# Matmuls into an unread PSUM bank between the last transposed weight tiles

**Profiler page.** One profiled execution on the slowest core, in us unless ns is written; L12 is line 12 of the kernel. 1 busy time (PEld: TensorE's weight loads), 2 busy tenths in 40 slices (PEclk: granted clock), 3 DMA queues, 4 the chain that ended last, 5 costly groups with the idle time before them and its releaser, 6 DMA issues.

```text
span 613.9 us, 8642 instructions; the slowest of 8 cores (610.8 to 613.9 us)
## 1 busy us (share of the span) xinstructions
PE 538.2 (88%) x3008; PEld 262.0 (43%) x3008; DVE 489.9 (80%) x539; ACT 376.9 (61%) x336; POOL 62.6 (10%) x88
## 2 busy tenths in 40 slices
PE   0227385599999999999999999999999999999995
PEld 0026253444444444444444444444444444444442
DVE  0578897678888888888888888888888888888855
ACT  0277766866666666666666666666666666666621
POOL 3011110001111111111111111111111111111100
PEclk9999677689999999999999999999999999999999
DMA  8838496236565565566567566565566566543414
GB/s 250 238 137 219 154 289 230 69 78 141 173 176 167 175 170 171 172 170 169 173 176 171 167 172 176 167 177 168 175 177 168 170 176 171 171 157 104 104 68 138
DMA packets 81052, 102.41 MB, mean 167 GB/s; under 512 B 70322, under 2 KB 70386, under 8 KB 70898
## 3 DMA queue, kind: packets, MB, share of 16 engines
q1 hardware_dynamic: 71600, 51.39, 35.2%
q0 software_dynamic: 6992, 49.82, 22.1%
q10 hardware_dynamic: 2418, 0.66, 0.5%
HBM read 52.05 MB, written 33.55 MB: 139 GB/s over the span
## 4 chain that ended last, share of the span: by engine, by line
PE 81%; DVE 10%; issue 3%; DMA 3%; ACT 2%; DVEq 0%; ACTq 0%
PE ffnps L530 71%; DVE wstat L331 4%; PE zps L519 4%; DMA wcrS<-Wcr 3%; PE zps L508 3%; PE tps L496 2%; DVE wT L348 1%; DVE stats L353 1%; DVE wq L342 1%; ACT zs L245 1%; DVE y L389 0%; ACT y L292 0%; ACT wq L205 0%; ACT wT L210 0%; DVE wstat L334 0%
## 5 line engine op out<-in xcount | busy, mean ns | idle before, releaser
L530 PE MATMUL ffnps<-wT,xT 128*128 128x512 f16 x2016 | 449.4, 381 | 0.0
L530 PEld LDWEIGHTS ffnps<-wT,xT 128*128 128x128 f16 x2016 | 195.8, 98 | 235.9 <-issue 5.1
L245 ACT ACTIVATE zs<-zps,stats 128x1024 f16<-128x1024 f32 x64 | 67.8, 1110 | 165.5 <-PE zps L519 165.5
L389 DVE SCALAR_TENSOR_TENSOR y<-ffnps,stats,brep 128x1024 f16<-128x1024 f32 x63 | 80.7, 1281 | 15.6 <-PE ffnps L530 15.5
L353 DVE TENSOR_REDUCE stats<-q 128x1 f32<-128x2048 f32 x32 | 72.9, 2278 | 8.9 <-ACT q L223 8.9
L410 DVE TENSOR_TENSOR ub<-zs,ub 128x2048 f32<-128x2048 f16 x31 | 71.1, 2293 | 3.6 <-DVE zs L407 0.5
L223 ACT ACTIVATE q<-ub,stats 128x2048 f32<-128x2048 f32 x32 | 64.1, 2004 | 3.0
L230 ACT ACTIVATE xn<-v,stats 128x2048 f16<-128x2048 f16 x32 | 63.6, 1987 | 0.0
L220 ACT ACTIVATE q<-ub 128x2048 f32<-128x2048 f32 x32 | 61.0, 1906 | 0.1
L496 PE MATMUL tps<-ident,wq 128*128 128x128 f16 x256 | 27.2, 292 | 37.4 <-DVE wq L342 37.1
L251 ACT ACTIVATE y<-y 128x2048 f16<-128x2048 f16 x31 | 59.1, 1908 | 0.0
(11 more groups left out here) (70 smaller groups left out, 228.4 us busy)
## 6 DMA issues: line engine op xcount, KB each, us to landing
ub<-u SPq DMA_DIRECT2D x32, 1024.0 KB, 7.9
out<-ub POOLq DMA_DIRECT2D x31, 1024.0 KB, 4.2
stg<-Wff POOLq DMA_DIRECT2D x16, 1024.0 KB, 7.0
wbrS<-Wbr ACTq DMA_DIRECT2D x1, 512.0 KB, 26.8
wcm<-Wcm POOLq DMA_DIRECT2D x2, 256.0 KB, 17.5
xT<-v SPq DMA_TRANSPOSE x32, 4.8
out<-ub SPq DMA_DIRECT2D x1, 512.0 KB, 3.6
out<-ub SPq DMA_DIRECT2D x2, 256.0 KB, 3.1
```

Of the source, the lines that this page charges most:

```text
L245: scalar.activation(out=zs[:, c % 2, h * 1024:(h + 1) * 1024], in_=zps[:, h * 1024:(h + 1) * 1024], func=ACT.Identity, scale=st(c, XS)).th ...
L389: vector.scalar_tensor_tensor(out=y16[:, c % 2, h * 1024:(h + 1) * 1024], in0=ffnps[:, h * 1024:(h + 1) * 1024], scalar=st(c, XS), in1=bre ...
L530: mm = tensor.matmul(ffnps[:, og * 512:(og + 1) * 512], xT[:, c % NX, t, :], wT[:, t, og * 512:(og + 1) * 512], start=(t == 0), stop=(t == ...
```

**Starting point.**

| what | value |
|---|---|
| time, median of 3 runs | 616.18 us (615.75 to 618.18) |
| the profiled execution's own time | 615.55 us |
| its span, slowest core | 613.9 us (cores 610.8 to 613.9) |
| TensorE busy | 538.2 us (88%) |
| VectorE busy | 489.9 us (80%) |
| ScalarE busy | 376.9 us (61%) |
| granted TensorE clock, mean by core | 0.940 to 0.962 |

**Reference program.**

```python
x = L0_attn_u
xn = _layernorm(x, axis=-1)
# s: low rank path
state = xn @ W_b_rank @ W_b_state
state = _apply_butterfly(state, A_factors)
s = state @ W_c_rank @ W_c_model + D_vec * xn
# ffn: weight and activations quantized by row to integers of -128..127
w_scale = max|weight| / 127;  w_q = round(weight / w_scale)
x_scale = max|xn| / 127;      x_q = round(xn / x_scale)
g = silu((x_q @ w_q.T) * x_scale * w_scale + bias)
x = x + s * g
```

**Change tried.** Behind each of the weight tiles 9 to 15, TensorE runs ten matmuls of 512 columns. Their weights are the identity, their moving operand is a part of `wT` that had been written by then, and they write the last bank of `ffnps`, which is not read before the second half of chunk 0 starts it anew.

```diff
             ffn(0, 0)
             for oc in range(9, NT):
                 wtile(oc)
+
+                for k in range(10):
+                    tensor.matmul(ffnps[:, 1536:2048], ident16[:], wT[:, k % 8, 0:512],
+                                  start=True, stop=True)
             tensor.wait_ge(wcm_ld, 32)
             tensor.wait_ge(d_we, NT)
             tensor.wait_ge(a_we, NT)
             z3(0)
             z2(1)
             ffn(0, 1)
```

**After the run.** Change in run time: -0.34%.

The changed kernel took 613.94 us in the median, against 615.57 us for the kernel before over as many runs (13 each). One run of the changed kernel fell into a slower state of the chip (717.6 us) and is left out of the ratio. That ratio is 0.9966 with a 95% interval of 0.9957 to 0.9975: faster by 0.34%, about 2.1 us (the two medians lie 1.6 us apart).

A forecast was written before the change was run, and what follows sets the result against it. VectorE was taken to set the pace at the tiles, and TensorE, never idle, from about 123 us on. 616.2 us less 1.3 us for the clock, nothing for the tiles, gave 614.9 us, range 612.8 to 617.4 us.

The forecast's parts named there:

- VectorE sets the pace between the tiles, and ten matmuls fit into the wait: Between weight tiles: VectorE's period is 4.01 us; tile and filler take 3.07 us at full clock, so they fit.
- The rival that ended slower: Clock falls between tiles on some core: tile and filler 6.2 us, last filler 4.3 us, about 623 us; slower 0.07.
- The faster tiles are worth nothing: At the weight tiles: the gain of 0.95 us each is off the path, except for the last; counted as nothing.
- The filler behind the last tile holds the next matmuls back: Behind the last tile: its filler holds the next matmuls until 118.9 instead of 118.39 us; about -0.3 to +0.4 us.
- Half of the clock's 2.6 us will survive, 1.3 us: First matmuls behind the tiles: 2.6 us to win if the clock survives the idle stretch; half counted, 1.3 us.

**Why the prediction was right in its direction and too small.**

The main cause: the change keeps TensorE's clock at its full level over the wait that follows the last weight tile, so that the first work behind it, 16 small matmuls and the 32 large ones of chunk 0's second half, takes 7.65 us (120.42 to 128.07 us on one core) instead of 10.13 us (122.19 to 132.32 us on the same core before). It took 7.65 us on seven of eight cores, against 9.30 to 10.13 us on all eight before. From there on TensorE is never idle, so what is won there arrives at the end. The time fell from 615.57 to 613.94 us, ratio 0.9966 (0.9957 to 0.9975), about 2.1 us. The prediction had 614.9 us, 1.3 us below the 616.2 us that three runs had given before; 0.6 us of its miss in the time is this starting value.

- **VectorE sets the pace between the tiles, and ten matmuls fit into the wait: right.** Tile and filler were put at 3.07 us and took 3.05 us; where VectorE sets the pace, from tile 12 to tile 14, the period stayed 4.01 us with 0.80 us of idle time left. The transposes of all seven tiles took 1.05 to 1.06 us on all eight cores, the time at full clock. The rival that ended slower, a clock that falls between the tiles so that tile and filler exceed the period, did not occur.
- **The faster tiles are worth nothing: right, and shown.** With the ten matmuls behind all tiles but the last, every one of these tiles ran at full clock and the kernel took as long as before (ratio 1.0000, 0.9991 to 1.0009).
- **The filler behind the last tile holds the next matmuls back: true in place, wrong as a judgment.** The prediction priced these ten matmuls as a delay alone, of -0.3 to +0.4 us, and did not ask which of the seventy the clock afterwards rests on. They are the ones that carry the gain: left alone, without the sixty others, they gave a ratio of 0.9967 (0.9955 to 0.9980). In the change their delay costs nothing, because ScalarE normalizes a chunk for 1.99 us before it evicts the result of the next four matmuls: the small matmuls that wait for this eviction began 35.3 us after the first matmul of chunk 0's first half, in the median of eight cores, against 35.5 us before. That step was argued correctly from ScalarE's order of work.
- **Half of the clock's 2.6 us will survive, 1.3 us: mis-sized.** The prediction feared the idle time that stays ahead of the small matmuls, near 2.4 us by its estimate and 2.14 to 2.15 us as measured. On seven of eight cores the clock survived it, the 32 matmuls took 7.08 us, and the way from the first matmul of chunk 0's first half to the last of its second half was 42.95 us in the median of the cores instead of 45.56, a gain of 2.6 us. On the eighth the clock fell behind the same idle time, the 32 took 8.77 us, and it was the slowest core of its execution. The metric goes by the slowest core and shows 2.1 us. Whether that core accounts for the rest is not shown: with its wait filled as well, all eight took 7.08 us, but the ratio, 0.9962 (0.9950 to 0.9974), can't be told from that of the change. Against it speaks that with the ten behind the last tile alone all eight took 7.08 us too, at a ratio of 0.9967. To count half was a guess with no row behind the share, and the range, 612.8 to 617.4 us, held anything from none of the 2.6 us to all of it.

What changed is the idle time between the last tile and the small matmuls. Before, two idle times, of 1.37 us and 2.77 us with 1.02 us of work between them, dropped the clock from 1.00 to 0.50 on six of eight cores (on the two others it was still at half); with the last filler only one of 2.15 us remains. That it is the idle time there, and nothing in the tiles, is shown from the other side too: with no matmul behind any tile and eight in the second of these waits, the tiles stayed as slow as before (1.86 us) and the ratio was 0.9962 (0.9949 to 0.9974).

The Trainium skill, "TensorE: Matmul & The Clock Gate", Part 1, says that the default state is throttled and that activity releases the throttle. This case agrees: the granted clock read 0.50 while TensorE transposed for 1.86 us in every 4.01 us, and 1.00 with all but 0.80 us of each wait filled. The same page of the Trainium skill, in "Wait — 56ns, not 53.3ns?", gives 215.7 ns for one matmul of 512 columns at the full clock; here 32 of them took 6.91 us, 0.216 us each.

Left open: why one core lost its clock behind an idle time of 2.14 us where seven kept it behind one of 2.14 to 2.15 us. The rows show that the clock differed, not why. One thing sets that core apart: its first half of chunk 0 took 7.88 us, 8.37 to 8.76 us on the seven others, so less of it had run at half clock. With the fillers behind all tiles but the last, too, the one core that kept its clock up to the small matmuls and lost it in the 32 was the one with the shortest first half (7.28 us against 8.33 to 8.70). Whether this earlier history decides was not tested.

**What to carry to other kernels.**

Work that only keeps TensorE's clock up pays where the path next runs on TensorE, here just behind the last weight tile; behind the tiles that another engine paced it earned nothing (ratio 0.9967 for ten matmuls behind the last tile, 1.0000 for sixty behind the six tiles ahead of it). So look for the last idle times ahead of the stretch that TensorE bounds, read the granted clock in the first two or three us behind them, and fill only those: ten matmuls did what seventy did. A filler ahead of a wait costs nothing as long as another engine's own work, not TensorE's result, sets when the wait ends; where it ran at half clock it did cost, 0.76 us on one core when it took 3.45 instead of 2.41 us, and about 1 us where eight matmuls took 3.14 instead of 1.89 us and outlasted the wait.

**What the runs showed of the hardware that was not expected.**

- The clock can be full and be lost again within one small step: it was up for the four matmuls at 118.39 us before the change (1.02 us, against 1.86 us for the same four at half clock on two other cores) and at 0.50 for the next work, 2.77 us later.
- Idle times of the same length ended differently: 2.14 us dropped the clock on one core, and 2.14 to 2.15 us kept it on the other seven.
- Without any filler the clock rose behind the last two tiles on six of eight cores; on the one shown it was 0.50 until 116 us, then 0.71 and 1.00 in the next two stretches of two us. These two tiles stood close together (idle 0.39 us between them, 0.55 and 0.70 us on the two cores where it did not rise), but that this is the reason is not shown: with the ten matmuls behind the last tile alone, the clock rose about as early on a core with 0.54 us between them (the ten took 2.44 us), and later on one with 0.39 us (3.45 us), the one whose first half of chunk 0 had taken 7.26 us against 8.55 to 8.75. The ten matmuls, run alone, took 2.41 to 2.51 us on the other seven cores, close to the 2.32 us at full clock.
